# Scores by head in four row tiles, K copied once, and the row maximum subtracted by TensorE in PSUM

## The chip, the cores and the metric

One Trainium2 chip, all 8 NeuronCores, each with 8 of the 64 images and no exchange between them. The metric is device time in microseconds of the slowest core. The profile names the engines PE (TensorE, its weight loads as PEld), DVE (VectorE), ACT (ScalarE), POOL (GpSimd) and SP (SyncE).

## What is computed

Two window attention layers with a group norm ahead of each and a residual around each, on images of 56 x 56 pixels with 128 channels. A window has 7 x 7 = 49 tokens, there are 4 heads of 32 channels. Layer 0 works on the image shifted by 3 pixels and masks pairs of tokens that the shift has brought together; layer 1 adds a relative position bias per head.

```python
x = x + L0(_gn(x), ...)          # shifted windows, attn_mask
x = x + L1(_gn(x), ...)          # rel_bias from bias_table
# each of them, per window:
qkv = xw @ qkv_w + qkv_b
attn = softmax(einsum('whqd,whkd->whqk', q, k) * scale + mask_or_bias)
out = einsum('whqk,whkd->whqd', attn, v) @ proj_w + proj_b
```

Everything is float32. Where the kernel uses the type fp32r for a matmul, it splits the operand into a rounded part and a rest (`xn_hi`, `xn_lo`, `o_hi`, `o_lo`) and adds three products.

## The kernel before

Channels lie on the 128 partitions. A strip is 7 rows of an image: 8 windows, 392 tokens. A core has 64 strips in each of two streams, "A" for layer 0 and "B" for layer 1, which lags by two images. So there are 128 steps; after 16 steps of A alone the streams alternate, and the last 16 are B alone. `walk` calls each engine's `step` with five strips at a time, `before`, `prev`, `cur`, `nxt`, `after`: each engine works on several strips in one step, in the order in which its `step` is written, and semaphores join the engines. There is no scheduler.

In one step TensorE does, in this order: the k and q projections of `nxt` (6 fp32r matmuls, L758 to L761), the output projection of `before` (L820 to L822), attention times values of `prev` (`attend`, L807), values of `nxt` (L792), scores of `nxt` (L768), the transposes of the probabilities of `cur` (L781).

Scores: the 49 queries of a window are the weights, and the moving operand holds K of two heads side by side, each with the other head's channels set to zero, so that 64 channels serve two heads at once. ScalarE makes these two halves of `k_pair` with two copies, `copy_keys` (L512), by a scale that is 1 or 0 (`one_head`). Two windows lie on partitions 0 to 48 and 64 to 112. Two heads (`hp`) share one PSUM bank of `score_banks`.

Softmax: VectorE adds the mask or bias in PSUM (`add_table`, L641 and L647), takes the negated maximum of each row (`row_max`, L653), and adds it to the scores, out to SBUF (`subtract_max`, L662, into `logits`). ScalarE takes the exponential (L498), VectorE the sums (L694) and their inverses (L701), GpSimd multiplies (L454), TensorE transposes, ScalarE copies the result to `probs_t` (L507). GpSimd also makes `xn_lo` (L443) and `o_lo` (L476). An fp32 matmul shows as two records of PE, an fp32r matmul and a transpose as one.

PSUM has eight banks: two of scores (the second also for values, `v_bank`), two of transposes (one also for the output projection, `y_bank`), q, k, and two of attention outputs.

Of the kernel before, what the change touches and what calls it, by code (L numbers as in the profile page):

```python
# [31 lines left out]
N = WS * WS  # L32
WPAD = 64
WINS = SIDE // WS
# [118 lines left out]
def window_attention_layers(nc, x, qkv_w, qkv_b, proj_w, proj_b, bias_rev, mask, ident_in, group_in, out):  # L153
    with ExitStack() as ctx:
# [11 lines left out]
        low_banks = ctx.enter_context(nc.psum_tensor("low_banks", [128, 4, 512], F32))  # L166
        score_banks = low_banks[:, 0:2, :]
        pt_banks = low_banks[:, 2:4, :]
        q_bank, k_bank = [ctx.enter_context(nc.psum_tensor(f"{b}_bank", [128, 512], F32)) for b in ("q", "k")]
        o_banks = ctx.enter_context(nc.psum_tensor("o_banks", [128, 2, 512], F32))  # L170
        v_bank, y_bank = score_banks[:, HP_ORDER[1], :], pt_banks[:, HP_ORDER[0], :]
        stat_cols = k_bank[:, TOK:TOK + 2]
# [14 lines left out]
        one_head = sb("one_head", [128, 2])  # L187
        b_k_pair = {s: sb(f"b_k_pair_{s}", [CH, 2]) for s in "AB"}
# [20 lines left out]
        k_pair = sb("k_pair", [128, WINS, 2, N])  # L209
        v_sb = [sb(f"v_sb{i}", [128, PAIRS, CH]) for i in range(3)]  # L210
        logits = sb("logits", [128, 2, PAIRS, 2, N])
        neg_max = sb("neg_max", [128, 2, PAIRS, 2])
# [30 lines left out]
        head_flags = sem("head_flags")  # L243
# [65 lines left out]

        def stat_copy(act):  # L310
            return lambda phase, s, image: (mean_copy if phase == MEAN else var_copy)(act, s, image)
# [13 lines left out]
        def score_logits(hp):  # L325

            return score_banks[:, hp, 0:PAIRS * 2 * N].rearrange("p (j h k) -> p j h k", h=2, k=N)
# [63 lines left out]
        def _(pool):  # L391
# [73 lines left out]
            def step(u, before, prev, cur, nxt, after):  # L465
# [7 lines left out]
                if prev is not None:  # L473

                    pool.wait_ge(o_hi_done, prev.n + 1)
                    nc.gpsimd.tensor_tensor(o_lo[:, :], o_t[:, :], o_hi[:, :].bitcast(F32), ALU.subtract)\  # L476
                        .then_inc(o_lo_done, 1)
# [6 lines left out]
        def _(act):  # L484
            act.dma_start(group_avg[:, :], group_in).then_inc(group_loaded, 16)
            act.wait_ge(head_flags, 1)
# [5 lines left out]
            def exponentials(st, k):  # L492


                at_least(act, shifted, st.n * 2 + k + 1)
                hp = HP_ORDER[k]
                dst = probs[:, 2 * hp:2 * hp + 2].rearrange("p h j k -> p j h k")[:, :, :, 0:N]
                nc.scalar.activation(dst, logits[:, hp], ACT.Exp).then_inc(exp_done, 1)  # L498
# [10 lines left out]
            def copy_keys(st, odd):  # L509

                at_least(act, k_done, st.n + 1)
                nc.scalar.activation(  # L512
                    k_pair[:, :, odd, :], k_bank[:, 0:TOK].rearrange("p (w k) -> p w k", k=N), ACT.Identity,
                    bias=b_k_pair[st.stream][:, odd:odd + 1], scale=one_head[:, odd:odd + 1]).then_inc(k_copied, 1)
# [6 lines left out]
            act.wait_ge(banks_set, 2)  # L521

            def step(u, before, prev, cur, nxt, after):
# [3 lines left out]
                for half in range(2):  # L527
                    if cur is not None:
                        exponentials(cur, half)
                    if nxt is not None:  # L530
                        copy_keys(nxt, half)
                if nxt is not None:
                    at_least(act, q_done, nxt.n + 1)
                    nc.scalar.activation(q_t[:, :], q_bank[:, 0:TOK], ACT.Identity, bias=b_q_scaled[nxt.stream][:, :],  # L534
                                         scale=SCALE[nxt.stream]).then_inc(q_copied, 1)
# [8 lines left out]
                if prev is not None:  # L544
                    at_least(act, o_done, prev.n + 1)
                    at_least(act, o_lo_done, prev.n)
                    for a in range(2):
                        src = o_banks[:, a, 0:PAIRS * N].rearrange("p (w i j) -> p w i j", i=WS, j=WS)
                        dst = o_t[:, :].rearrange("p (i w a j) -> p w a i j", w=PAIRS, a=2, j=WS)[:, :, a]
                        nc.scalar.activation(dst, src, ACT.Identity, bias=b_qkv[prev.stream][:, 2:3])\  # L550
                            .then_inc(o_copied, 1)
                at_phase(cur, (MEAN, VAR), stat_copy(act), order="BA")
                if prev is not None:
                    at_least(act, o_copied, 2 * prev.n + 2)
                    at_least(act, y_done, prev.n)
                    nc.scalar.copy(o_hi[:, :], o_t[:, :]).then_inc(o_hi_done, 1)  # L556
# [4 lines left out]
        def _(dve):  # L561
            nc.vector.memset(eps[:, :], GN_EPS)
            for h in range(HEADS):
                for odd in range(2):
                    flag = nc.vector.memset(one_head[h * HD:(h + 1) * HD, odd:odd + 1], float(h % 2 == odd))
            flag.then_inc(head_flags, 1)
            nc.vector.memset(k_bank[:, :], 0.0).then_inc(banks_set, 1)
            for b in (q_bank[:, :], o_banks[:, 0, :], o_banks[:, 1, :]):
                nc.vector.memset(b, 0.0)
            nc.vector.memset(low_banks[:, :, :].rearrange("p h c -> p (h c)"), 0.0).then_inc(banks_set, 1)  # L570
# [33 lines left out]
            dve.wait_ge(head_flags, 1)  # L604
            for s in "AB":
                nc.vector.tensor_scalar(b_k_pair[s][:, :], one_head[:, :], b_qkv[s][:, 1:2], None, ALU.mult)
# [23 lines left out]
            def add_table(st, k):  # L630
# [3 lines left out]
                at_least(dve, scores_done, st.n * 2 + k + 1)  # L634
                scores = score_logits(hp)
                if st.stream == "A":
# [3 lines left out]
                    table = bass.AP(table.tensor, table.offset, [table.ap[0], [N, PAIRS - first], [0, 2], [1, N]])  # L640
                    nc.vector.tensor_tensor(scores[:, first:], scores[:, first:], table, ALU.add).then_inc(biased, 1)  # L641
                else:
# [3 lines left out]
                    table = bass.AP(table.tensor, table.offset, [table.ap[0], [0, PAIRS], [N, 2], [1, N]])  # L646
                    nc.vector.tensor_tensor(scores, scores, table, ALU.add).then_inc(biased, 1)  # L647

            def row_max(st, k):
# [3 lines left out]
                nc.vector.tensor_reduce(neg_max[:, hp], score_logits(hp), AX.X, ALU.max, negate=True)\  # L653
                    .then_inc(max_done, 1)

            def subtract_max(st, k):

                hp = HP_ORDER[k]
                at_least(dve, max_done, st.n * 2 + k + 1)
                top = neg_max[:, hp]  # L660
                top = bass.AP(top.tensor, top.offset, [top.ap[0], [2, PAIRS], [1, 2], [0, N]])
                nc.vector.tensor_tensor(logits[:, hp], score_logits(hp), top, ALU.add).then_inc(shifted, 1)  # L662
# [41 lines left out]
            def step(u, before, prev, cur, nxt, after):  # L704
                if cur is not None:
                    sum_probs(cur, 0)
                if after is not None:
                    normalise(after)
                if cur is not None:
                    invert_sums(cur, 0)  # L710
                    sum_probs(cur, 1)
                    invert_sums(cur, 1)
# [8 lines left out]
                at_phase(cur, (CHAN,), lambda phase, s, image: channel_stats(s, image))  # L721
                if before is not None:
                    add_residual(before)
                if nxt is not None:
                    add_table(nxt, 0)
                    row_max(nxt, 0)
                    add_table(nxt, 1)
                    subtract_max(nxt, 0)
                    row_max(nxt, 1)
                    subtract_max(nxt, 1)  # L730
# [5 lines left out]
        def _(pe):  # L736
# [6 lines left out]
            pe.wait_ge(banks_set, 2)  # L743
# [19 lines left out]
            def scores(hp):  # L763

                channels = slice(2 * hp * HD, (2 * hp + 2) * HD)
# [134 lines left out]
```

## Time and profile before

| | us |
|---|---|
| median of 3 runs | 808.82 (808.69 to 810.36) |
| the profiled execution, span of its slowest core (core 2) | 806.7 |
| spans of the 8 cores | 803.0 to 806.7 |
| PE busy | 782.6 |
| DVE busy | 715.4 |
| ACT busy | 715.5 |
| POOL busy | 489.9 |

Busy time is from first to last moment of each instruction, and matmuls overlap each other, so it is less than the sum of the single durations. Mean granted clock of TensorE over the cores: 0.982 to 0.992 of full speed. What a stage costs PE is best read as the time from the start of its first matmul to the start of the next stage's first.

### The profile page before, as it was taken

The page shows a single profiled execution, that of the slowest core. Times are in us where ns is not written, and L with a number is a line of the kernel's source. Part 1 is how long each engine was busy: PE and PEld are TensorE (multiplying, and loading weights), DVE is VectorE, ACT ScalarE, POOL GpSimd, SP SyncE. Part 2 cuts the span into 40 slices and gives each one's busy share as a digit, 9 for nine tenths or more (in the row PEclk, how much of TensorE's full clock was granted, in tenths as well). Part 3 has the DMA queues.
Part 4 walks back from the last instruction along what each step waited for, and adds up shares of the span by engine and source line. Part 5 has one row for each costly group of instructions (what it writes and reads, how often), then busy time and mean ns, then how long its engine had stood idle before and what let it go on. Part 6 is the DMA issues. An engine that isn't in the chain of part 4 may idle for free.

```text
span 806.7 us, 37043 instructions; the slowest of 8 cores (803.0 to 806.7 us)
## 1 busy us (share of the span) xinstructions
PE 782.6 (97%) x15568; PEld 702.3 (87%) x15568; DVE 715.4 (89%) x1738; ACT 715.5 (89%) x1570; POOL 489.9 (61%) x642
## 2 busy tenths in 40 slices
PE   4799999999999999999999999999999999999996
PEld 4689898898998898988888898888889899898994
DVE  4799999999999999999999999998988988988884
ACT  0499999999999999999999999999999999999995
POOL 1266576666765756656666666656666566666563
PEclk9699999999999999999999999999999999999997
DMA  7300110011111011111101111000000000000011
GB/s 219 91 4 3 46 51 25 23 44 44 29 44 44 27 40 38 45 33 45 40 31 45 34 33 48 24 13 23 23 12 24 23 14 22 24 33 32 34 42 42
DMA packets 22317, 30.42 MB, mean 38 GB/s; under 512 B 4823, under 2 KB 21128, under 8 KB 22152
## 3 DMA queue, kind: packets, MB, share of 16 engines
q1 hardware_dynamic: 21032, 27.65, 11.0%
q8 instruction: 124, 2.03, 1.0%
q10 hardware_dynamic: 1120, 0.40, 0.2%
q14 instruction: 41, 0.34, 0.1%
HBM read 15.16 MB, written 12.85 MB: 35 GB/s over the span
## 4 chain that ended last, share of the span: by engine, by line
PE 88%; DVE 4%; ACT 3%; issue 2%; DMA 2%; ACTq 0%; POOL 0%; SPq 0%; POOLq 0%; DVEq 0%
PE low_banks L768 24%; PE low_banks L792 16%; PE low_banks L781 14%; PE o_banks L807 10%; PE k_bank L758 3%; PE q_bank L758 3%; PE low_banks L820 3%; PE q_bank L761 3%; PE k_bank L761 3%; PE low_banks L821 3%; PE k_bank L759 3%; PE q_bank L759 3%; PE low_banks L822 3%; DMA ident<-in_ident 1%; ACT probs L498 1%
## 5 line engine op out<-in xcount | busy, mean ns | idle before, releaser
L454 POOL TENSOR_TENSOR probs<-probs,inv_sums 128x392 f32<-128x392 f32 x256 | 212.4, 852 | 230.8 <-DVE inv_sums L701 230.6
L768 PE MATMUL low_banks<-k_pair,q_t 64*49 64x98 f32 x4096 | 213.2, 251 | 1.0 <-ACT q_t L534 0.2
L768 PEld LDWEIGHTS low_banks<-k_pair,q_t 64*49 64x49 f32 x4096 | 182.5, 121 | 20.3 <-issue 2.5
L476 POOL TENSOR_TENSOR o_lo<-o_t,o_hi 128x392 fp32r<-128x392 f32 x128 | 132.0, 1031 | 54.3 <-ACT o_hi L556 54.3
L507 ACT COPY probs_t<-low_banks 128x392 f32<-128x392 f32 x256 | 112.1, 488 | 45.2 <-PE low_banks L781 45.2
L662 DVE TENSOR_TENSOR logits<-low_banks,neg_max 128x392 f32<-128x392 f32 x256 | 143.5, 561 | 4.4
L653 DVE TENSOR_REDUCE neg_max<-low_banks 128x8 f32<-128x392 f32 x256 | 143.4, 560 | 4.4
L498 ACT ACTIVATE probs<-logits 128x392 f32<-128x392 f32 x256 | 138.1, 540 | 6.0 <-DVE logits L662 4.5
L694 DVE TENSOR_REDUCE sums<-probs 128x8 f32<-128x392 f32 x256 | 138.8, 542 | 3.0
L781 PE MATMUL low_banks<-ident,probs 113*128 113x113 f32 x1024 | 127.8, 268 | 1.5 <-DVE y_t L678 1.4
L443 POOL TENSOR_TENSOR xn_lo<-xn,xn_hi 128x392 fp32r<-128x392 f32 x128 | 121.0, 945 | 12.1 <-ACT xn_hi L538 12.1
L781 PEld LDWEIGHTS low_banks<-ident,probs 113*128 113x128 f32 x1024 | 100.6, 141 | 18.8 <-DVE y_t L678 1.6
L807 PEld LDWEIGHTS o_banks<-probs_t,v_sb 49*32 49x32 f32 x8192 | 86.2, 106 | 32.9 <-issue 32.9
L647 DVE TENSOR_TENSOR low_banks<-low_banks,bias_tab 128x392 f32<-128x392 f32 x128 | 72.8, 569 | 38.4 <-PE low_banks L768 38.0
L807 PE MATMUL o_banks<-probs_t,v_sb 49*32 49x49 f32 x8192 | 103.7, 212 | 0.0
L512 ACT ACTIVATE k_pair<-k_bank,b_k_pair_A,one_head 128x392 f32<-128x392 f32 x128 | 85.0, 665 | 1.8 <-PE k_bank L761 1.8
L512 ACT ACTIVATE k_pair<-k_bank,b_k_pair_B,one_head 128x392 f32<-128x392 f32 x128 | 85.7, 670 | 0.0
L543 ACT COPY v_sb<-low_banks 128x512 f32<-128x512 f32 x128 | 75.4, 589 | 5.3 <-PE low_banks L792 1.0
L792 PE MATMUL low_banks<-w_qkv_A,xn 128*128 128x128 f32 x512 | 75.4, 291 | 0.0
L538 ACT CAST xn_hi<-xn 128x392 fp32r<-128x392 f32 x128 | 66.8, 522 | 9.5 <-DVE xn L627 9.5
L792 PE MATMUL low_banks<-w_qkv_B,xn 128*128 128x128 f32 x512 | 74.1, 288 | 0.0
L556 ACT CAST o_hi<-o_t 128x392 fp32r<-128x392 f32 x128 | 66.6, 520 | 3.5
(108 smaller groups left out, 1304.1 us busy)
## 6 DMA issues: line engine op xcount, KB each, us to landing
out<-y_t SPq DMA_DIRECT2D x64, 196.0 KB, 2.1
xr<-in_x SPq DMA_DIRECT2D x56, 206.5 KB, 2.6
xr<-in_x SPq DMA_DIRECT2D x8, 295.0 KB, 2.9
bias_tab<-in_bias_rev SPq DMA_DIRECT2D x49, 0.8 KB
mask_tab<-in_mask SPq DMA_DIRECT2D x1, 196.0 KB, 5.9
w_qkv_B<-in_qkv_w_B SPq DMA_DIRECT2D x1, 192.0 KB, 6.2
w_qkv_A<-in_qkv_w_A ACTq DMA_DIRECT2D x1, 192.0 KB, 6.4
group_avg<-in_group ACTq DMA_DIRECT2D x1, 64.0 KB, 4.3
```

The costliest lines, as they stand in the source:

```text
L443: nc.gpsimd.tensor_tensor(xn_lo[:, :].rearrange("p (w q) -> p w q", q=N), windows_of(xn[st.parity]), xn_hi[:, :].bitcast(F32).rearrange("p ...
L454: nc.gpsimd.tensor_tensor(heads, heads, inv, ALU.mult).then_inc(probs_done, 1)
L476: nc.gpsimd.tensor_tensor(o_lo[:, :], o_t[:, :], o_hi[:, :].bitcast(F32), ALU.subtract)\
L498: nc.scalar.activation(dst, logits[:, hp], ACT.Exp).then_inc(exp_done, 1)
L512: nc.scalar.activation(k_pair[:, :, odd, :], k_bank[:, 0:TOK].rearrange("p (w k) -> p w k", k=N), ACT.Identity, bias=b_k_pair[st.stream][: ...
L653: nc.vector.tensor_reduce(neg_max[:, hp], score_logits(hp), AX.X, ALU.max, negate=True)\
L662: nc.vector.tensor_tensor(logits[:, hp], score_logits(hp), top, ALU.add).then_inc(shifted, 1)
L694: nc.vector.tensor_reduce(sums[:, 2 * hp:2 * hp + 2, :].rearrange("p h j -> p (h j)"), heads, AX.X, ALU.add).then_inc(sums_done, 1)
L768: last = nc.tensor.matmul(score_banks[half * WPAD:half * WPAD + N, hp, j * 2 * N:(j + 1) * 2 * N], q_t[channels, win * N:(win + 1) * N], k ...
L781: last = nc.tensor.transpose(pt_banks[:, hp, b * 128:b * 128 + PAIR_ROWS], probs[0:PAIR_ROWS, 2 * hp + h2, 2 * pp:2 * pp + 2, :].rearrange ...
L792: last = nc.tensor.matmul(v_bank[:, b * CH:(b + 1) * CH], tokens[:, b * 2 * WPAD:(b + 1) * 2 * WPAD], w[:, 2 * CH:3 * CH], start=True, sto ...
L807: last = nc.tensor.matmul(o_banks[channels, a, block * N:(block + 1) * N], v_sb[st.n % 3][keys, block, channels], probs_t[keys, h // 2, h ...
```

## The change

- `score_banks` becomes four banks, one for each head; each holds 4 window pairs of 49 columns with a pitch of 50 (`KPAD`). q and k projections now go to the two banks of attention outputs, values and the output projection to the two banks of transposes.
- K is copied once, as it is, to `k_t`. A score matmul takes one head and one window: 32 channels, 49 queries, 49 keys. The four heads lie in four row tiles of the array, the two windows of a pair in two column tiles. There are 32 in place of 16.
- VectorE still adds the table and takes the negated maximum (now of type fp32r). TensorE adds it to the scores in PSUM: an identity as weights, and the maximum, repeated 50 times, as moving operand; one matmul of 200 columns for each head. ScalarE's exponential reads PSUM; `logits` is gone.
- The attention output is copied by one instruction in window order; `o_hi` and `o_lo` bring it into row order.
- The order on PE, ACT and DVE is new.

```diff
+        score_banks = ctx.enter_context(nc.psum_tensor("score_banks", [128, HEADS, 512], F32))
+        pt_banks = ctx.enter_context(nc.psum_tensor("pt_banks", [128, 2, 512], F32))
         o_banks = ctx.enter_context(nc.psum_tensor("o_banks", [128, 2, 512], F32))
+        k_bank, q_bank = o_banks[:, 0, :], o_banks[:, 1, :]
+        v_bank, y_bank = pt_banks[:, HP_ORDER[0], :], pt_banks[:, HP_ORDER[1], :]
...
+            def scores(st):
+
+                for j in range(PAIRS):
+                    for half in range(2):
+                        win = 4 * (j // 2) + 2 * half + j % 2
+                        tokens = slice(win * N, (win + 1) * N)
+                        for h in range(HEADS):
+                            channels = slice(h * HD, (h + 1) * HD)
+                            last = nc.tensor.matmul(
+                                score_banks[half * WPAD:half * WPAD + N, h, j * KPAD:j * KPAD + N],
+                                q_t[channels, tokens], k_t[channels, tokens],
+                                start=j == 0, stop=False, skip_group_check=True)
+                last.then_inc(scores_done, 1)
+
+            def subtract_max(st, k):
+
+                hp = HP_ORDER[k]
+                at_least(pe, max_done, st.n * 2 + k + 1)
+                for h in (2 * hp, 2 * hp + 1):
+                    top = neg_max[:, h]
+                    top = bass.AP(top.tensor, top.offset, [top.ap[0], [1, PAIRS], [0, KPAD]])
                     last = nc.tensor.matmul(
...
+                        score_banks[:, h, 0:PAIRS * KPAD].rearrange("p (j k) -> p j k", k=KPAD),
+                        ident_r[:, :], top, start=False, stop=True, skip_group_check=True)
+                last.then_inc(shifted, 1)
...
-                for half in range(2):
-                    if cur is not None:
-                        exponentials(cur, half)
-                    if nxt is not None:
-                        copy_keys(nxt, half)
+                at_phase(prev, (MEAN, VAR), stat_copy(act), order="BA")
                 if nxt is not None:
...
+                    copy_keys(nxt)
+                if cur is not None:
+                    exponentials(cur, 0)
+                if nxt is not None:
+                    copy_queries(nxt)
+                if cur is not None:
+                    exponentials(cur, 1)
...
+                    src = o_banks[:, :, 0:PAIRS * N].rearrange("p a (w q) -> p a w q", q=N)
+                    dst = o_t[:, :].rearrange("p (w a q) -> p a w q", a=2, q=N)
+                    nc.scalar.activation(dst, src, ACT.Identity, bias=b_qkv[prev.stream][:, 2:3])\
+                        .then_inc(o_copied, 1)
```

TensorE in the middle of a step, before: output projection, attention times values, values, scores in two halves, transposes.

```order
L820 MATMUL low_banks<-o_hi,w_proj_hi_B 128x392 [waits o_hi_done,o_lo_done,pt_copied,y_taken]
L821 MATMUL low_banks<-o_hi,w_proj_lo_B 128x392
L822 MATMUL low_banks<-o_lo,w_proj_hi_B 128x392
L807 MATMUL o_banks<-probs_t,v_sb 32x49 [waits o_copied,pt_copied]
L807 MATMUL o_banks<-probs_t,v_sb 32x49 x31
L792 MATMUL low_banks<-w_qkv_A,xn 128x128 [waits shifted]
L792 MATMUL low_banks<-w_qkv_A,xn 128x128 x3
L768 MATMUL low_banks<-k_pair,q_t 49x98 [waits q_copied,k_copied]
L768 MATMUL low_banks<-k_pair,q_t 49x98 x7
L768 MATMUL low_banks<-k_pair,q_t 49x98 [waits v_copied]
L768 MATMUL low_banks<-k_pair,q_t 49x98 x7
L781 MATMUL low_banks<-ident,probs 128x113 [waits probs_done,y_taken]
```

And after, the same stretch of TensorE, from behind the projections; L780 is the identity matmul.

```order
L780 MATMUL score_banks<-neg_max,ident_r 128x200
L780 MATMUL score_banks<-neg_max,ident_r 128x200 [waits max_done]
L780 MATMUL score_banks<-neg_max,ident_r 128x200
L803 MATMUL pt_banks<-w_qkv_B,xn 128x128 [waits v_copied,pt_copied]
L803 MATMUL pt_banks<-w_qkv_B,xn 128x128 x3
L829 MATMUL pt_banks<-o_hi,w_proj_hi_A 128x392 [waits o_hi_done,o_lo_done,y_taken,pt_copied]
L830 MATMUL pt_banks<-o_hi,w_proj_lo_A 128x392
L831 MATMUL pt_banks<-o_lo,w_proj_hi_A 128x392
L818 MATMUL o_banks<-probs_t,v_sb 32x49 [waits pt_copied,v_copied,q_copied,k_copied]
L818 MATMUL o_banks<-probs_t,v_sb 32x49 x31
L767 MATMUL score_banks<-k_t,q_t 49x49 [waits exp_done]
L767 MATMUL score_banks<-k_t,q_t 49x49 x31
```

Values moved from behind the attention matmuls to ahead of the output projection, and the scores, now one block with one wait, follow the attention matmuls.

VectorE around the scores, before (a step of layer 1): table and maximum of the first half, table of the second, then the subtractions between.

```order
L694 TENSOR_REDUCE sums<-probs 128x8 [waits exp_done]
L701 RECIPROCAL inv_sums<-sums 128x8 [waits probs_done,sums_done]
L575 BN_STATS bn_A<-xr 128x6 [waits x_loaded5]
L672 SCALAR_TENSOR_TENSOR x1r<-low_banks,b_proj_A,xr 128x7x56 [waits y_done]
L647 TENSOR_TENSOR low_banks<-low_banks,bias_tab 128x392 [waits bias_in,scores_done]
L653 TENSOR_REDUCE neg_max<-low_banks 128x8 [waits biased]
L647 TENSOR_TENSOR low_banks<-low_banks,bias_tab 128x392 [waits scores_done]
L662 TENSOR_TENSOR logits<-low_banks,neg_max 128x392 [waits max_done]
L653 TENSOR_REDUCE neg_max<-low_banks 128x8 [waits biased]
L662 TENSOR_TENSOR logits<-low_banks,neg_max 128x392 [waits max_done]
```

And after, one step of VectorE with layer 0's mask at its end.

```order
L632 TENSOR_SCALAR xn<-x1r,cur_mean_B,cur_rstd_B 128x8x49 [waits x1_padded,stats_cur_B,v_done]
L685 BN_STATS bn_B<-x1r 128x6 [waits y_taken]
L693 TENSOR_REDUCE sums<-probs 128x8 [waits exp_done]
L700 RECIPROCAL inv_sums<-sums 128x8 [waits probs_done,sums_done]
L693 TENSOR_REDUCE sums<-probs 128x8 [waits exp_done]
L700 RECIPROCAL inv_sums<-sums 128x8 [waits probs_done,sums_done]
L677 SCALAR_TENSOR_TENSOR y_t<-pt_banks,b_proj_B,x1r 128x392 [waits y_stored0,y_done]
L647 TENSOR_TENSOR score_banks<-score_banks,mask_tab 128x2x49 [waits scores_done] x2
L659 TENSOR_REDUCE neg_max<-score_banks 128x8 [waits biased] x2
```

The two subtractions are gone, both tables stand ahead of both maxima, and the normalisation and statistics of other strips stand ahead of the sums.

## Rows read from the trace of the kernel before

**Rows 1.** The page, parts 1 and 2: busy time and shares, granted clock.

```profile
PE 782.6 (97%) x15568; PEld 702.3 (87%) x15568; DVE 715.4 (89%) x1738; ACT 715.5 (89%) x1570; POOL 489.9 (61%) x642
...
PEclk9699999999999999999999999999999999999997
```

**Rows 2.** Waits: engine, output, line, waited for; us in total, times, longest.

```profile
ACT probs_t L507 <- PE low_banks L781: 45.2, 129, 1.5
```

**Rows 3.** Timeline of PE in one step: start us, us, instruction, count.

```profile
402.74 0.43 PE L758 MATMUL k_bank<-xn_hi,w_hi_B 128*128 128x392 f32 x1
...
403.90 0.34 PE L820 MATMUL low_banks<-o_hi,w_proj_hi_A 128*128 128x392 f32 x1
404.08 0.34 PE L821 MATMUL low_banks<-o_hi,w_proj_lo_A 128*128 128x392 f32 x1
...
404.52 0.81 PE L807 MATMUL o_banks<-probs_t,v_sb 49*32 49x49 f32 x64
405.26 1.16 PE L792 MATMUL low_banks<-w_qkv_B,xn 128*128 128x128 f32 x8
406.35 1.67 PE L768 MATMUL low_banks<-k_pair,q_t 64*49 64x98 f32 x32
407.95 0.99 PE L781 MATMUL low_banks<-ident,probs 113*128 113x113 f32 x8
408.71 0.43 PE L758 MATMUL k_bank<-xn_hi,w_hi_A 128*128 128x392 f32 x1
```

**Rows 4.** Timeline of PE: the first k projection and the last.

```profile
24.60 0.67 PE L758 MATMUL k_bank<-xn_hi,w_hi_A 128*128 128x392 f32 x1 [6.95 <-ACT xn_hi L538]
...
786.13 0.43 PE L758 MATMUL k_bank<-xn_hi,w_hi_B 128*128 128x392 f32 x1
```

**Rows 5.** Weight loads: groups by line (busy us, mean ns), then PEld's timeline.

```profile
L768 PEld LDWEIGHTS low_banks<-k_pair,q_t 64*49 64x49 f32 x4096 | 182.5, 121 | 20.3 <-issue 2.5
...
L807 PEld LDWEIGHTS o_banks<-probs_t,v_sb 49*32 49x32 f32 x8192 | 86.2, 106 | 32.9 <-issue 32.9
...
404.52 0.67 PEld L807 LDWEIGHTS o_banks<-probs_t,v_sb 49*32 49x32 f32 x64 [0.25 <-issue]
405.26 0.97 PEld L792 LDWEIGHTS low_banks<-w_qkv_B,xn 128*128 128x128 f32 x8
406.35 1.46 PEld L768 LDWEIGHTS low_banks<-k_pair,q_t 64*49 64x49 f32 x32
```

**Rows 6.** Timeline of DVE in a step of layer 1.

```profile
405.42 0.51 DVE L694 TENSOR_REDUCE sums<-probs 128x8 f32<-128x392 f32 x1
405.95 0.20 DVE L701 RECIPROCAL inv_sums<-sums 128x8 f32<-128x8 f32 x1
...
407.31 0.57 DVE L647 TENSOR_TENSOR low_banks<-low_banks,bias_tab 128x392 f32<-128x392 f32 x1 [0.19 <-PE low_banks L768]
407.92 0.57 DVE L653 TENSOR_REDUCE neg_max<-low_banks 128x8 f32<-128x392 f32 x1
408.40 0.56 DVE L647 TENSOR_TENSOR low_banks<-low_banks,bias_tab 128x392 f32<-128x392 f32 x1
408.87 0.55 DVE L662 TENSOR_TENSOR logits<-low_banks,neg_max 128x392 f32<-128x392 f32 x1
```

**Rows 7.** Timeline of ACT, the middle of a step.

```profile
404.56 0.54 ACT L498 ACTIVATE probs<-logits 128x392 f32<-128x392 f32 x1
405.00 0.66 ACT L512 ACTIVATE k_pair<-k_bank,b_k_pair_B,one_head 128x392 f32<-128x392 f32 x1
405.56 0.58 ACT L534 ACTIVATE q_t<-q_bank,b_q_scaled_B 128x392 f32<-128x392 f32 x1
406.03 0.52 ACT L538 CAST xn_hi<-xn 128x392 fp32r<-128x392 f32 x1
```

**Rows 8.** Timeline of POOL: two products, then the low part.

```profile
405.57 1.66 POOL L454 TENSOR_TENSOR probs<-probs,inv_sums 128x392 f32<-128x392 f32 x2 [1.26 <-DVE inv_sums L701]
407.19 0.94 POOL L443 TENSOR_TENSOR xn_lo<-xn,xn_hi 128x392 fp32r<-128x392 f32 x1
```

More of the change, by code:

```diff
@@ L186, in window_attention_layers @@
         b_proj = {s: sb(f"b_proj_{s}", [CH, 1]) for s in "AB"}
[L187 to L188 removed]
+        ident_r = sb("ident_r", [128, 128], F32R)
         b_q_scaled = {s: sb(f"b_q_scaled_{s}", [CH, 1]) for s in "AB"}
@@ L546, in step @@
                     at_least(act, o_lo_done, prev.n)
[L547 to L554, printed above, removed]
+                    src = o_banks[:, :, 0:PAIRS * N].rearrange("p a (w q) -> p a w q", q=N)
+                    dst = o_t[:, :].rearrange("p (w a q) -> p a w q", a=2, q=N)
+                    nc.scalar.activation(dst, src, ACT.Identity, bias=b_qkv[prev.stream][:, 2:3])\
+                        .then_inc(o_copied, 1)
+                    at_least(act, o_copied, prev.n + 1)
                     at_least(act, y_done, prev.n)
-                    nc.scalar.copy(o_hi[:, :], o_t[:, :]).then_inc(o_hi_done, 1)
+                    nc.scalar.copy(in_rows(o_hi), from_windows(o_t)).then_inc(o_hi_done, 1)
             walk(step)
@@ L561, in _ @@
         def _(dve):
[L562 to L570, printed above, removed]
+            nc.vector.memset(eps[:, :], GN_EPS).then_inc(eps_set, 1)
+            for b in (o_banks, pt_banks, score_banks):
+                nc.vector.memset(b[:, :, :].rearrange("p h c -> p (h c)"), 0.0).then_inc(banks_set, 1)
             def chunk_stats(c):
@@ L761, in project @@
                 return nc.tensor.matmul(bank[:, 0:TOK], w_high[:, cols], xn_lo[:, :], start=False, stop=True)
-            def scores(hp):
-                channels = slice(2 * hp * HD, (2 * hp + 2) * HD)
-                for win in range(WINS):
-                    j, half = place(win)
+            def scores(st):
[16 more added lines that the diff above has]
+                    top = bass.AP(top.tensor, top.offset, [top.ap[0], [1, PAIRS], [0, KPAD]])
                     last = nc.tensor.matmul(
-                        score_banks[half * WPAD:half * WPAD + N, hp, j * 2 * N:(j + 1) * 2 * N],
-                        q_t[channels, win * N:(win + 1) * N],
-                        k_pair[channels, win].rearrange("p h k -> p (h k)"), start=True, stop=True)
-                last.then_inc(scores_done, 1)
+                        score_banks[:, h, 0:PAIRS * KPAD].rearrange("p (j k) -> p j k", k=KPAD),
+                        ident_r[:, :], top, start=False, stop=True, skip_group_check=True)
+                last.then_inc(shifted, 1)
             def transpose_probs(st, k):
```

128 lines of the change are left out of this document (65 added, 63 removed).

## The prediction

> **What bounds the kernel now.** I read the shares of busy time first: PE 97%, VectorE and ScalarE 89% each, GpSimd 61%, and the clock of PE granted in full from the second slice on [rows 1]. Averages don't say who waits, so the list of waits came next. The longest of ScalarE is for the transposed probabilities, 45.2 us in 129 pieces, 0.35 us a step [rows 2]; in the whole list PE itself has no wait that comes back in each step. Then one step in PE's timeline, k projection to k projection: 402.74 to 408.71, that is 5.97 us with no hole [rows 3]. The kernel makes 128 such steps, the first k projection starting at 24.60 and the last at 786.13 [rows 4], so 127 intervals carry the span of 806.7 us. What PE's step costs, start to start [rows 3]: k and q projections 1.16, output projection 0.62, attention times values 0.74, values 1.09, scores 1.60, transposes 0.76. PE is the bound, and an edit pays by what it takes from this sum, as long as no other engine's chain becomes longer than what is left.
>
> **Scores.** Before, 16 matmuls of 98 columns run as 32 records in 1.60 us; two heads share a matmul, and half of the K operand is zero. After, 32 matmuls of 49 columns (64 records) run on a 4 by 2 grid of array tiles. No row shows that form. The nearest is attention times values: also 64 records with 49 moving columns, on 2 by 4 tiles, eight on each tile, and its region takes 0.74 us [rows 3]. The difference is the weight load: 49 columns in place of 32, in the loads' own rows 121 ns against 106 ns [rows 5]. If load and matmul of one tile follow each other, each of the 8 rounds grows by 15 ns, 0.12 us in all: **0.86 us**. The low bound is 0.74 (the load is hidden). The high bound by rows is no overlap beyond what scores have today: their 32 loads spread over 1.46 us, 43 ns each [rows 5], so 64 would take 2.8 us. I take 0.86 since the form with eight tiles is far nearer than the one with two. Gain 0.74 us per step.
>
> **Subtracting the maximum on PE.** Added: 4 fp32r matmuls, 200 moving columns each, weights a 128x128 identity. The fp32r matmuls with 392 columns start 0.18 us apart [rows 3], so columns alone would give 0.09. But each needs a 128-column load, and the eight loads for values spread over 0.97 us of which the last is 0.19: (0.97 - 0.19)/7 = 0.11 us each [rows 5]. I take 4 x 0.11 = **0.45 us**. Low bound 0.36. High bound, if a short fp32r matmul fell to the pace of plain fp32: values take two records of 0.11 for 128 columns, 1.74 ns a column, so 200 columns 0.35 and four of them 1.40 us.
>
> **Values** move from behind the attention matmuls, where the array changes its tiling, to behind other full-array matmuls. 8 x 0.11 = **0.90** in place of 1.09: the 0.19 is the change of tiling there, which the new order does not have, since attention and scores now stand side by side. The change from attention to scores is inside the 0.74.
>
> **PE's sum after:** 1.16 + 0.45 + 0.90 + 0.62 + 0.74 + 0.86 + 0.76 = **5.49 us**, 0.48 less.
>
> **VectorE** loses two subtractions per step. Neighbours on this engine that don't wait for each other start 0.47 to 0.48 us apart (407.92, 408.40, 408.87) [rows 6], so with 0.19 idle in a step now [rows 6] its load falls from 5.78 to about 4.8 us. Hidden before and after, so it pays nothing by itself. But the order is new: both halves of the scores come with one semaphore, then table, table, maximum, maximum, and PE's second pair of identity matmuls waits for the last. By [rows 6]: three starts at 0.48, the last maximum's own 0.56, and 0.05 for each of two handovers (an estimate; a table's end at 407.88 and the maximum that needs it at 407.92 lie 0.04 apart): 2.10 us. PE in that time has the transposes 0.76, projections 1.16 and the first pair 0.22, less 0.07 by which the last score matmul's end lies behind the start of the transposes (1.67 busy in a region of 1.60 [rows 3]): 2.07 us. The two chains are level. With layer 1's full bias table PE waits some hundredths, with layer 0's mask of one window pair it does not. I add 0.03 on average: **5.52 us**.
>
> **ScalarE** loses one key copy: 405.00 to 405.56, 0.56 us [rows 7]. Two half copies of the attention output become one. By the 0.35 idle of [rows 2] its step holds 5.6 us of work now and some 4.9 after. The exponential now reads PSUM rather than SBUF; the q copy, 392 elements from PSUM, takes 0.58 against the exponential's 0.54 [rows 7], so 0.04 either way, hidden. The chain behind the first identity pair is what may bite: exponential, q copy, exponential (0.44 + 0.47 + 0.54 [rows 7]), sum 0.53 and inverse 0.20 [rows 6], GpSimd's product 0.83 [rows 8], four handovers 0.20: 3.2 us, and PE reaches the second half of the transposes 0.22 + 0.90 + 0.62 + 0.74 + 0.86 + 0.38 = 3.7 us later. It holds by 0.5. The score banks are single, and the next scores wait for both exponentials: 1.5 against 2.5 us, safe.
>
> **GpSimd** goes on from that product to the low part of the next normalised strip, 0.94 [rows 8], which the third matmul of the next k projection needs: 3.2 + 1.0 = 4.2 against 3.34 + 0.76 + 0.40 = 4.5 us. It holds by 0.3. Its subtraction for the attention output now reads in window order; it comes right behind, and the output projection that needs it comes a whole set of projections, identity matmuls and values later.
>
> **Startup and tail** (24.6 us, and 20.6 from the last k projection's start [rows 4]) keep their work; zero.
>
> **Sum.** 127 x (5.97 - 5.52) = 57.2, so a span of 749.5; the median stands 2.1 us above the profiled span (808.8 against 806.7). **752 us.**
>
> **A page that speaks against it.** In the rows of attention times values, 64 matmul records lie in 0.81 us and their loads in 0.67 [rows 3, 5]: about 10 ns from start to start. The Trainium skill, TensorE: Matmul & The Clock Gate, section "Wait — 56ns, not 53.3ns?", says that starts never lie closer than some 25 ns however few the columns. By that rule 64 score records alone would take 1.6 us, as long as the 32 do now, and the change would gain nothing there. The trace disagrees at 10 ns.
>
> **Rivals.**
> (1) *Handovers become the bound.* VectorE's table and maximum now span two banks with a pitch of 50, and the chains on VectorE and PE are level, so any 0.1 more on each of its four steps is waited out with the bias table. For it: no slack at all. Against: only every second step has the full table. 0.2 us a step on average: 5.72, 777 us. Still faster.
> (2) *The identity matmuls run at plain fp32's pace* (slower). One mechanism: short fp32r matmuls with a repeated operand are paced by column at 1.74 ns. It decides from 0.48 + 0.45 = 0.93 us for the four, 0.23 each. At its price of 1.40 the step is 6.47 and the time 871 us. Against: every fp32r row runs at 0.18 per 392 columns; but all rows have 392.
> (3) *Small matmuls on four row tiles don't overlap as those on four column tiles do.* Scores today use two tiles at a time and need 43 ns for a record of 98 columns [rows 5]; half the columns at no better overlap is 22 ns, so the region is 63 x 0.022 + 0.13 (from the last start to the next stage) = 1.5 us, the step 6.16, the time 832 us, slower. It decides from 1.34 us. Against: the attention row. The page's rule above would put it at 857 us.
> (4) *The change does less than it says*: scores at 1.3 us and everything else as summed, no difference.
>
> **Chances.** Forecast 0.62; rival 1 0.22; rival 2 0.08; rival 3 0.04; rival 4 0.02; another slowing 0.02. Faster by over 0.2% (about what a measurement of this kernel can tell from no change): 0.84; same 0.02; slower 0.14. The range: below, scores at 0.74 with no waits, 5.37 us, 733; I stop at 737, since both would have to hold. Above, rival 1 with twice its price, 5.85, 793 us. 737 to 795 leaves out rivals 2 and 3 and little else.
>
> **What would show it.** In the profile after: the step between k projections 5.5 us (5.4 to 5.6); scores' region 0.86; identity matmuls 0.11 apart; values' region 0.90; PE's wait for the maximum near zero, and in layer 1's steps only; VectorE and ScalarE under 90% busy with waits for PE. I am wrong if the identity matmuls lie over 0.2 us apart, if the score region passes 1.3, or if PE shows a wait of 0.1 or more in each step for the maximum, the exponential or the transposes' input.

## The result, and the profile after

The changed kernel takes **865.38 us** (median of 4 runs, 864.32 to 866.78), beside 808.86 us for the kernel before in the same comparison: ratio 1.0695, 95% interval 1.068 to 1.0711. It is 7% slower; 752 us, and faster, was predicted. In some runs the cores of one die show a lower clock than the others and take longer, and ratios leave such runs out.

The head of the page after, to be read against [rows 1]:

```profile
span 863.3 us, 45987 instructions; the slowest of 8 cores (848.8 to 863.3 us)
...
PE 764.0 (88%) x20176; PEld 700.1 (81%) x20176; DVE 603.3 (70%) x1471; ACT 630.6 (73%) x1314; POOL 485.4 (56%) x642
...
q8 instruction: 161, 2.64, 1.3%
...
PE 79%; issue 10%; DVE 4%; POOL 3%; DMA 2%; ACTq 0%; ACT 0%; SPq 0%; POOLq 0%; DVEq 0%
```

Every engine is less busy than before, TensorE too (782.6 us then). No engine has become the bound; a tenth of the last chain is "issue", time in which the engine waited for nothing that the profile shows. The list of waits (engine, output and line, what ended the wait: us in total, times, longest) says where:

```profile
ACT probs_t L518 <- PE pt_banks L792: 105.5, 83, 3.1
DVE score_banks L653 <- PE score_banks L767: 69.6, 62, 2.7
DVE score_banks L647 <- PE score_banks L767: 69.5, 60, 2.9
...
PE score_banks L767 <- issue: 59.6, 43, 2.1
...
PE pt_banks L792 <- issue: 11.6, 10, 1.5
```

VectorE and ScalarE wait for PE, and PE, in the middle of its scores or right behind them, for nothing visible: 53 times, 71.2 us. Two stretches of PE's timeline show a step without such a wait and one with it (start, us, what, and in brackets the idle time before):

```profile
404.48 0.84 PE L767 MATMUL score_banks<-k_t,q_t 32*49 32x49 f32 x64
405.25 0.99 PE L792 MATMUL pt_banks<-ident,probs 113*128 113x113 f32 x8
406.01 0.43 PE L754 MATMUL o_banks<-xn_hi,w_hi_B 128*128 128x392 f32 x1
...
407.17 0.58 PE L780 MATMUL score_banks<-neg_max,ident_r 128*128 128x200 f32 x4
407.59 1.08 PE L803 MATMUL pt_banks<-w_qkv_B,xn 128*128 128x128 f32 x8
408.42 0.43 PE L829 MATMUL pt_banks<-o_hi,w_proj_hi_A 128*128 128x392 f32 x1
408.69 0.34 PE L830 MATMUL pt_banks<-o_hi,w_proj_lo_A 128*128 128x392 f32 x1
408.86 0.34 PE L831 MATMUL pt_banks<-o_lo,w_proj_hi_A 128*128 128x392 f32 x1
409.14 0.81 PE L818 MATMUL o_banks<-probs_t,v_sb 49*32 49x49 f32 x64
409.88 0.84 PE L767 MATMUL score_banks<-k_t,q_t 32*49 32x49 f32 x64
```

Start to start: scores 0.77, transposes 0.76, k and q 1.16, identity matmuls 0.42, values 0.83, output projection 0.72, attention 0.74. That is 5.40 us, against 5.49 in the prediction. And 15 us earlier:

```profile
389.09 0.81 PE L818 MATMUL o_banks<-probs_t,v_sb 49*32 49x49 f32 x64
389.83 0.82 PE L767 MATMUL score_banks<-k_t,q_t 32*49 32x49 f32 x62
392.55 0.29 PE L767 MATMUL score_banks<-k_t,q_t 32*49 32x49 f32 x2 [1.90 <-issue]
392.77 0.99 PE L792 MATMUL pt_banks<-ident,probs 113*128 113x113 f32 x8
393.53 0.42 PE L754 MATMUL o_banks<-xn_hi,w_hi_B 128*128 128x392 f32 x1
...
394.07 0.53 PE L757 MATMUL o_banks<-xn_lo,w_hi_B 128*128 128x392 f32 x1
394.39 0.53 PE L754 MATMUL o_banks<-xn_hi,w_hi_B 128*128 128x392 f32 x1
394.72 0.53 PE L755 MATMUL o_banks<-xn_hi,w_lo_B 128*128 128x392 f32 x1
395.05 0.53 PE L757 MATMUL o_banks<-xn_lo,w_hi_B 128*128 128x392 f32 x1
```

PE stops after 62 of 64 score records, 1.90 us long. What follows it runs with 0.33 us between the starts of fp32r matmuls instead of 0.18. The busy times by stretch (PE, PEld, DVE, ACT, POOL, then granted clock, DMA share, GB/s) give the reason:

```profile
389.00:392.50 3.50, 1.65 (x127) 1.37 (x126) 1.19 (x3) 1.92 (x4) 3.46 (x4) 1.00 0.31 75
393.80:397.20 3.40, 3.40 (x15) 3.40 (x15) 1.95 (x5) 2.28 (x6) 0.00 (x0) 0.50 0.02 5
403.80:409.30 5.50, 5.50 (x183) 5.12 (x190) 4.41 (x12) 4.86 (x12) 3.56 (x5) 1.00 0.27 78
```

After the idle time the granted clock was 0.50, the level of 1.2 GHz, for 3.40 us. In the trace of before no such stretch begins within the 127 intervals; here 20 do, 75.1 us in all, and each begins during a stop of 1.3 to 2.1 us without a releaser or within 2 us of its end. (In both traces a stretch from the startup reaches up to 10 us into the first steps; it is not counted here or below.)

**The sum.** The intervals between first k projections average 6.42 us (6.00 before), and 51 of 127 are shorter than 5.7 us. Against 5.50, the point below which a quarter of them lie, 127 x 0.92 = 117 us are lost. PE's waits without releaser, 71.2 us, and half of the 75.1 us at half clock, 37.5, an estimate, make 109.

**Where the waits stand.** If PE's records (matmuls, loads and its queue's own instructions, 41,275 in this trace) are counted from the first, 52 of the 54 idle times of PE above 0.5 us within the steps stand at the same place of the count modulo 256 (the remainder after division by 256; give or take one or two, as a load and its matmul are two records). These 52 are all that have no releaser. The DMA queue called "instruction" carried 161 packets of 16 KB (2.64 MB), and 41,275 / 161 = 256.4; before, 124 packets for 31,808 records, 256.5. So a packet brings 256 of PE's instructions, and the stops keep step with the packets. Around the stop above, the DMA view of 389.0 to 390.5 shows this queue's single packet:

```profile
GB/s 0 0 0 0 0 0 0 0 0 0 0 0 0 0 0 0 0 437 0 0 0 0 0 0 0 0 0 0 0 0 0 0 0 0 0 0 0 0 0 0
...
q8 instruction: 1, 0.02, 5.4%
```

It began at 389.65 (the 18th of 40 slices), took 1.30 by its record, and PE went on at 392.55, 1.6 us after it had landed. Over the stops above 0.5 us, PE resumed 2.2 to 2.9 us after the start of the latest packet and 1.2 to 1.6 us after its landing. Small stops included, the timing sorts all block ends of this trace: at the 58 where PE stopped, the packet had landed 0.7 us or less before PE got there, or not yet; at the 102 others it had landed 1.0 us or more before. In the trace of before it was always 1.8 us or more, and 4.3 in the middle. No packet was asked for far ahead: each began 0.5 us or more (1.2 in the middle) after PE had passed the end of the block before. The change raises the stream from 248.5 to 322.5 instructions a step: scores are 128 in place of 64 (an fp32 matmul is two records of PE and two of PEld), the identity matmuls 8. And it sets attention and scores side by side, 256 instructions in 1.5 us.

The Trainium skill, Runtime: NRT & Kernel Launch, section "Instruction fetch mechanics", says that an engine's instructions come in 16 KiB blocks of 256 by a DMA queue of its own, which the packets here agree with. It also says that crossing a block's end is mostly hidden, since instructions are issued more slowly than they are fetched. By that rule the step would have stayed at 5.5 us; the trace disagrees, with 71 us of waits.

### The profile page after: what moved, and what is told of

Same layout as the page of the kernel before. It is cut to its first block, busy times and chain, and to the rows that moved or that the text cites. A ratio compares the mean times of both kernels' runs of the same rounds, so it can differ in the third digit from the quotient of the medians.

```text
span 863.3 us, 45987 instructions; the slowest of 8 cores (848.8 to 863.3 us)
## 1 busy us (share of the span) xinstructions
PE 764.0 (88%) x20176; PEld 700.1 (81%) x20176; DVE 603.3 (70%) x1471; ACT 630.6 (73%) x1314; POOL 485.4 (56%) x642
## 3 DMA queue, kind: packets, MB, share of 16 engines
q8 instruction: 161, 2.64, 1.3%
## 4 chain that ended last, share of the span: by engine, by line
PE 79%; issue 10%; DVE 4%; POOL 3%; DMA 2%; ACTq 0%; ACT 0%; SPq 0%; POOLq 0%; DVEq 0%
PE pt_banks L792 13%; PE pt_banks L803 13%; PE score_banks L767 11%; PE o_banks L818 10%; PE score_banks L780 7%; PE o_banks L754 6%; PE o_banks L757 6%; PE o_banks L755 5%; PE pt_banks L829 3%; PE pt_banks L831 2%; PE pt_banks L830 2%; POOL probs L464 1%; DMA ident<-in_ident 1%; DVE sums L693 1%; POOL o_lo L486 1%
## 5 line engine op out<-in xcount | busy, mean ns | idle before, releaser
L518 ACT COPY probs_t<-pt_banks 128x392 f32<-128x392 f32 x256 | 114.7, 487 | 113.8 <-PE pt_banks L792 105.5
L767 PE MATMUL score_banks<-k_t,q_t 32*49 32x49 f32 x8192 | 116.9, 217 | 59.9 <-issue 59.6
L767 PEld LDWEIGHTS score_banks<-k_t,q_t 32*49 32x49 f32 x8192 | 95.4, 119 | 73.8 <-issue 65.3
L508 ACT ACTIVATE probs<-score_banks 128x392 f32<-128x392 f32 x256 | 129.6, 506 | 30.3 <-PE score_banks L780 26.3
L792 PE MATMUL pt_banks<-ident,probs 113*128 113x113 f32 x1024 | 137.1, 278 | 14.5 <-issue 11.6
L659 DVE TENSOR_REDUCE neg_max<-score_banks 128x8 fp32r<-128x392 f32 x256 | 131.5, 555 | 0.0
L792 PEld LDWEIGHTS pt_banks<-ident,probs 113*128 113x128 f32 x1024 | 108.0, 149 | 22.9 <-issue 15.2
L780 PEld LDWEIGHTS score_banks<-neg_max,ident_r 128*128 128x128 f32 x512 | 86.4, 206 | 3.0 <-DVE neg_max L659 1.1
L780 PE MATMUL score_banks<-neg_max,ident_r 128*128 128x200 f32 x512 | 86.3, 291 | 0.8 <-DVE neg_max L659 0.8
L559 ACT COPY v_sb<-pt_banks 128x512 f32<-128x512 f32 x128 | 77.5, 606 | 1.5 <-PE pt_banks L803 1.1
```

What stands on the lines that cost most here:

```text
L508: nc.scalar.activation(probs[:, 2 * hp:2 * hp + 2, :, 0:N], score_logits(hp), ACT.Exp)\
L518: nc.scalar.copy(dst, src).then_inc(pt_copied, 1)
L659: nc.vector.tensor_reduce(neg_max[:, 2 * hp:2 * hp + 2, :], score_logits(hp), AX.X, ALU.max, negate=True)\
L767: last = nc.tensor.matmul(score_banks[half * WPAD:half * WPAD + N, h, j * KPAD:j * KPAD + N], q_t[channels, tokens], k_t[channels, tokens] ...
L780: last = nc.tensor.matmul(score_banks[:, h, 0:PAIRS * KPAD].rearrange("p (j k) -> p j k", k=KPAD), ident_r[:, :], top, start=False, stop=T ...
L792: last = nc.tensor.transpose(pt_banks[:, hp, b * 128:b * 128 + PAIR_ROWS], probs[0:PAIR_ROWS, 2 * hp + h2, 2 * pp:2 * pp + 2, :].rearrange ...
```

## The experiments

Theory (**supply**): the stream outruns the supply of instructions. Rivals: the identity matmuls and the handovers they need cost more than counted; or the small matmuls stall for a reason of the array itself. Times are medians; the kernel before stood at 808.1, 808.6 and 807.9 us in the three comparisons. The table behind the experiments sets all but the first side by side.

**1. The kernel before, with attention's matmuls issued twice.** More instructions, nothing of the change.

```diff
-                for block in range(PAIRS):
+                for block in 2 * tuple(range(PAIRS)):
```

> The kernel before, with all attention times values matmuls issued twice in a row (the second set writes the same values again). Nothing of the change is in it: no row tiles, no identity matmul, no new order. It adds 128 TensorE instructions to some 245 of a step. Theory (instruction fetch: TensorE's stream comes in blocks of 256 instructions, and in the changed kernel two blocks never take less than 8.3 us): the step's own work is 5.97 + 0.74 = 6.71 us, which gives 903 us; two sets of attention matmuls in a row put 512 instructions into about 7.5 us, so stalls of up to 1 us without any releaser appear, all at one position modulo 256 of the stream, the granted clock falls after some of them, and the time is 925 to 980 us. Rivals (the row tiles stall, or a handover of the score banks does): no stalls, 903 us.

1030.41 us (1014.2 to 1034.85). The four runs spread by 2% and the profiled one is the slowest of them, so no ratio is given, and the trace serves for the places of the waits above all. They came, in a kernel whose own trace had none:

```profile
PEld o_banks L807 <- issue: 104.3, 173, 2.1
PE o_banks L807 <- issue: 65.0, 45, 2.0
```

All 51 that have no releaser and exceed 0.5 us stood at one place of the count modulo 256. Waits of this kind need nothing of the change. A step has 376.5 instructions here, and a quarter of the steps are under 6.57 us, which makes 57 per us. The size, over 1000 in place of 925 to 980, was missed: the steps of this trace hold some 170 us at 1.2 GHz, most of it in stretches of 6.8 us and not 3.4, more than I had allowed for. Why they are longer here is open.

**2. The changed kernel with half of attention** (even windows only, 258.5 instructions a step).

```diff
-                    for a in range(2):
+                    for a in range(1):
```

> The changed kernel without half of the attention times values matmuls (the odd windows' output is left out, so its output is not the reference's). Row tiles, identity matmuls, order and all waits are as in the changed kernel; a step has 258 TensorE instructions in place of 322. Theory of instruction fetch: no stalls ahead of or inside the scores, clock 0.98 or more, step 5.0 to 5.2 us, 690 to 710 us. Rivals (row tiles, or handover of the score banks): the stalls of 1.4 to 2 us in every fourth or fifth step stay, 815 us or more.

761.28 us (760.86 to 762.04), ratio 0.9425, 0.9409 to 0.9441. Attention's 0.37 us a step are worth some 47 us; 104 went. The waits without releaser fell from 73 to 20 us and the slow clock from 75 to 7. They did not vanish, and 690 to 710 was wrong: at about 5.3 us a step other waits end last, as experiment 6 shows.

**3. The changed kernel without the identity matmuls**; the exponential waits for the maximum itself, and nothing is subtracted.

```diff
-                at_least(act, shifted, st.n * 2 + k + 1)
+                at_least(act, max_done, st.n * 2 + k + 1)
...
-                if cur is not None:
-                    subtract_max(cur, 0)
-                    subtract_max(cur, 1)
```

> The changed kernel without the identity matmuls: the maximum is computed but not subtracted. A step has 314 TensorE instructions and 0.42 us less work. Theory of instruction fetch: 314 instructions need about as long as 322, so the stalls stay, grow longer, and the time falls by less than 25 us, 840 to 865 us. Rival (my second rival in the prediction, the identity matmuls are what costs): 812 us or less, with the stalls gone or fewer.

820.28 us (819.77 to 821.29), ratio 1.0154, 1.0139 to 1.0169. That is 45 us less than the changed kernel, 0.35 a step, a little less than the 0.42 that they take in the timeline. The rival that they carry the loss falls, since the waits stay:

```profile
PEld score_banks L767 <- issue: 71.9, 45, 2.3
PE score_banks L767 <- issue: 65.6, 42, 2.2
```

The time is 20 us below the 840 to 865 of the theory, which had allowed for less than 25 us of gain, and 8 above the rival's 812. The waits decide: the steps hold 76.6 us of them with eight instructions fewer, 72.8 with all.

**4 and 5. bf16 for one of the two groups of small matmuls.** bf16 (bfloat16, two bytes a number) needs one pass, so half the instructions: 258.5 a step in both. In 4, values and transposed probabilities are rounded to bf16, in 5 q and K.

```diff
+BF16 = mybir.dt.bfloat16
-        v_sb = [sb(f"v_sb{i}", [128, PAIRS, CH]) for i in range(3)]
+        v_sb = [sb(f"v_sb{i}", [128, PAIRS, CH], BF16) for i in range(3)]
-        probs_t = sb("probs_t", [128, 2, 2, 2, 2, N])
+        probs_t = sb("probs_t", [128, 2, 2, 2, 2, N], BF16)
```
```diff
-        q_t = sb("q_t", [128, TOK])
-        k_t = sb("k_t", [128, TOK])
+        q_t = sb("q_t", [128, TOK], BF16)
+        k_t = sb("k_t", [128, TOK], BF16)
```

> The changed kernel with values and transposed probabilities rounded to bfloat16 (less exact than the reference's float32), so that each attention matmul is one pair of instructions and not two. 258 TensorE instructions in a step, all matmuls of the changed kernel kept. Theory of instruction fetch: no stalls, clock 0.98 or more, attention's region falls from 0.74 to about 0.4, 680 to 710 us. Rivals: the stalls stay, 810 us or more.

760.86 us (760.67 to 762.06), ratio 0.942, 0.9406 to 0.9434: the same as experiment 2 at the same count, though nothing is left out. Too high for the expectation, as there, and the waits without releaser, expected to go, were 41.3 us, 30 of them at block ends.

> The changed kernel with q and k rounded to bfloat16 (less exact), so that each score matmul is one pair of instructions: the score burst is halved, the attention burst stays whole, 258 TensorE instructions in a step as in the two runs with half or bfloat16 attention. Theory of instruction fetch: about their time, 745 to 775 us, a few short stalls left, all at the same position modulo 256 as before. Rivals: if the four row tiles as such stall, the stalls stay at over 60 us in all and the time over 800 us.

775.7 us (770.42 to 777.17), ratio 0.9584, 0.9543 to 0.9625, just above the expected 745 to 775. The waits left are not few: 45.4 us, 36 of them at block ends.

**6. bf16 for both groups**, 194.5 instructions a step (the two diffs above together).

> The changed kernel with both bfloat16 roundings: 194 TensorE instructions in a step. Theory of instruction fetch: no stall without a releaser is left, the clock stays at 0.98 or more, and the step is set by the chain exponential, sum, product, low part: 5.1 to 5.3 us, 685 to 715 us. Rivals: stalls stay.

**741.29 us** (740.46 to 744.31), ratio 0.9178, 0.9146 to 0.9209, the fastest of all. The scores no longer wait without a releaser. What PE waits for instead is named by the list of waits:

```profile
PE pt_banks L793 <- DVE y_t L678: 37.2, 60, 1.4
PE pt_banks L793 <- DVE x1r L672: 34.6, 47, 1.8
```

The transposes share a bank with the output projection and wait until VectorE's residual has read it: 0.57 us a step, on PE's path. It keeps the time above the 685 to 715 expected; that next bound, not the supply, was sized wrongly. The slow clock came here too, for 20.5 us in six stretches, each at or behind stops of 1.3 to 1.8 us that end with VectorE's residual. So stops of another origin cost clock as well.

**7. The kernel before, with experiment 4's bf16**, as the control.

> The kernel before with values and transposed probabilities rounded to bfloat16, the control for the best run so far: what the rounding alone gives. TensorE had no hole, so the step falls by what the attention region falls, about 0.3 us: 5.65 us, 765 to 775 us, no stalls. If so, the change on top of it is worth only about 1%; if the kernel before has its own next bound, 780 us or more.

795.82 us (794.98 to 797.01), ratio 0.9846, 0.9828 to 0.9864. The 13 us are an eighth of what the same edit gave the changed kernel (105). The expected 765 to 775 was missed, and the other case, 780 or more by a next bound, came. The waits tell why it gave no more, a wait for ScalarE's q copy taking PE's place as the bound:

```profile
PE low_banks L769 <- ACT q_t L535: 33.5, 109, 0.7
```

**8. The changed kernel with the output projection between attention and scores**, to part the two dense stages.

```diff
-                at_phase(prev, (MEAN, VAR), stat_copied(pe))
-                if before is not None:
-                    project_outputs(before)
...
                     attend(prev)
+                at_phase(prev, (MEAN, VAR), stat_copied(pe))
+                if before is not None:
+                    project_outputs(before)
```

> The changed kernel with the output projection moved in between attention and scores on TensorE: all instructions stay, 322 in a step, but the two bursts of 128 no longer touch. Theory of instruction fetch: the mean demand stays, only the densest stretch is thinner by 0.6 us, so the stalls become shorter but don't go: 825 to 855 us. If the adjacency alone (the change from one tiling to another, or the handover of the score banks) made the stalls, they go and the time is below 780 us.

915.08 us (914.59 to 927.36), ratio 1.1318, 1.1297 to 1.1338: slower than the changed kernel, and outside what I had expected. A quarter of its steps are under 5.88 us, 0.38 above the changed kernel's, so the new order costs by itself; and the waits stay, now 66.4 us in 46 at the scores. That the two stages stand side by side is not what makes the waits. Whether more room between them would help was not tried.

**9. Experiment 6 with attention and scores both issued twice over**: bf16, but the changed kernel's 322.5 instructions.

```diff
-                for j in range(PAIRS):
+                for j in 2 * tuple(range(PAIRS)):
...
-                for block in range(PAIRS):
+                for block in 2 * tuple(range(PAIRS)):
```

> The changed kernel with the bf16 operands of the run before it (q, k, values and transposed probabilities), but attention and scores both issued twice over, the second time on top of the first. That makes TensorE's stream as long as the changed kernel's, 322.5 instructions a step instead of 194.5, with single-pass bf16 matmuls instead of the two passes of fp32; nothing else of the changed kernel's waits is different. With bf16 alone, no wait without a releaser stood before the scores, and the time was 741 us. Theory (the number of instructions in a short time outruns their supply, whatever they compute): the waits without a releaser come back at the scores and attention, 40 or more of 1 to 2.5 us, all at the same place of the stream counted in blocks of 256, with slow-clock stretches behind them, and the time is 835 to 870 us. Rival (fp32 matmuls with four row tiles stall by themselves, and bf16 cured that): no such waits; the second copies add what the first cost in the timeline, 0.23 and 0.45 us, less the 0.3 that the transposes wait now: 5.7 to 5.9 us a step, 770 to 800 us.

850.27 us (847.21 to 854.97), ratio 1.0527, 1.0481 to 1.0574. This separates the count from the kind of matmul. The waits are back at the same place, 49 of 57 above 0.5 us at the same count modulo 256 as in the changed kernel (the other eight have a releaser):

```profile
404.10 0.67 PE L819 MATMUL o_banks<-probs_t,v_sb 49*32 49x49 bf16 x64
404.70 0.63 PE L768 MATMUL score_banks<-k_t,q_t 32*49 32x49 bf16 x57
407.53 0.22 PE L768 MATMUL score_banks<-k_t,q_t 32*49 32x49 bf16 x7 [2.21 <-issue]
```

By the list of waits:

```profile
PE score_banks L768 <- issue: 63.6, 41, 2.3
```

The rival's 770 to 800 falls. Whether the matmuls are fp32 or bf16 does not matter, their number does.

**10. The kernel before with both bf16 edits** (`k_pair` in place of `k_t`), the control for experiment 6.

> The kernel before, with q, K, values and transposed probabilities in bf16 (152.5 instructions a step of TensorE's stream): the control for the 741 us that the changed kernel gives with the same four tiles in bf16. With values and probabilities alone in bf16 it stood at 796 us, PE waiting for ScalarE's q copy in most steps. Theory (freed of the supply of instructions, the change itself pays): this kernel stays bound by ScalarE and VectorE, which it loads with the second key copy and the subtraction, 780 to 800 us, so that the change is worth 40 us or more at equal types. Rival (the gain was only the smaller types): 760 us or less.

749.6 us (749.14 to 749.9), ratio 0.9274, 0.9259 to 0.929. I had expected 780 to 800; what came is the rival's case, 760 or less. So with the supply out of the way the change is worth 749.6 to 741.3 us, 1%, and most of experiment 6's gain is that of the smaller type. There both kernels stand at other waits, this one at ScalarE's copies (51.9 us for `v_sb`, 13.9 for `q_t`, against the scores).

Side by side (without experiment 1, whose runs spread), from the traces, in the order of the rate. "Step" is the quarter point of the 127 intervals (a quarter are shorter), a step with few or no stops; the rate is the count by that step; the last two are PE's idle time that nothing in the profile ends, and the time at 1.2 GHz, both within the steps.

| kernel | instructions a step | step | per us | no releaser, us | slow clock, us |
|---|---|---|---|---|---|
| before, both bf16 (10) | 152.5 | 5.35 | 29 | 7.0 | 13.7 |
| before, attention bf16 (7) | 184.5 | 5.79 | 32 | 2.9 | 0 |
| after, both bf16 (6) | 194.5 | 5.30 | 37 | 0.6 | 20.5 |
| before | 248.5 | 5.97 | 42 | 0.0 | 0 |
| after, half attention (2) | 258.5 | 5.31 | 49 | 20.3 | 6.8 |
| after, attention bf16 (4) | 258.5 | 5.31 | 49 | 41.3 | 10.2 |
| after, scores bf16 (5) | 258.5 | 5.31 | 49 | 45.4 | 30.7 |
| after, projection between (8) | 321.5 | 5.88 | 55 | 87.8 | 88.7 |
| after | 322.5 | 5.50 | 59 | 72.8 | 75.1 |
| after, both bf16, twice (9) | 322.5 | 5.32 | 61 | 80.6 | 81.9 |
| after, no identity (3) | 314.5 | 5.14 | 61 | 76.6 | 85.3 |

The kernels fall in three groups: up to 42 instructions per us nearly nothing (the 7.0 of experiment 10 are 150 gaps that average 0.05 us), at 49 some 20 to 45 us, from 55 on 73 to 88. Part of the waits at 49 (in experiment 4, 69 that average 0.16 us, 11 us in all) do not stand at a block's end; what they are is open.

## Why the prediction was wrong

- **The step that failed** is none of the terms but the sum over them: it took PE's rate to be set by the array and by the other engines. The part "Scores" doubled the number of records and costed them by the array alone (0.86 us). Their instructions have to be brought in as well, and at 322.5 a step that supply is late 53 times in 128 steps. It costs 71 us of stops and, by the clock, some 37 more: the step averaged 6.42 us, not 5.52. No rival named it; only the unnamed "another slowing", with 0.02, left room for it.
- **Scores**: 0.77 us, inside 0.74 to 0.86. Rival 3 (no overlap on row tiles, 832 us) is wrong: the 64 records lie in one 0.84 us row, 10 to 12 ns from start to start. By the Trainium skill, TensorE: Matmul & The Clock Gate, section "Wait — 56ns, not 53.3ns?", starts never lie closer than some 25 ns; this form disagrees, as attention's does. (With the 1.6 us that the prediction works out by that rule its sum is 846 us, not the 857 given there.)
- **Identity matmuls**: 0.42 us for the four, 0.45 predicted; experiment 3 prices them at 0.35, though its waits differ a little too. Rival 2 gave 871 us, near the 865 measured, by a mechanism that is wrong: they lie 0.11 apart, not 0.35. A time that fits is no evidence for its cause.
- **Values and output projection**: 0.83 and 0.72 against 0.90 and 0.62, together 0.03 more. Values lost more than the 0.19. The output projection now comes behind fp32 matmuls, and 0.27 lie between its first two starts (408.42, 408.69), where behind k and q it was 0.18 (403.90, 404.08 in [rows 3]). The step to attention did not change: 0.28 from the last projection matmul now (408.86 to 409.14), 0.26 before, where attention began at 404.52:

```profile
404.26 0.34 PE L822 MATMUL low_banks<-o_lo,w_proj_hi_A 128*128 128x392 f32 x1
```

- **VectorE and PE level** (rival 1): PE's wait for the maximum is 1.9 us in the whole run, by the view of that line. The wait of 0.03 a step was not there.
- **ScalarE, GpSimd**: PE's waits for ScalarE's key and q copies and for GpSimd's product don't appear among the large ones; their chains held, as predicted.
- **Startup and tail**: first k projection 24.8, last 840.2, 23.1 us from there to the end of the span against 20.6; 2.5 us were missed. The undisturbed step, 5.4 to 5.5, was right; 127 of 5.5 would have made 749 (24.8 + 698.5 + 23.1 + 2.1). That is an estimate: no run has the fp32 form without the stops.

## What to carry to other kernels

Count TensorE's instructions per microsecond beside its columns. Here about 42 went unnoticed and 49 did not; small fp32 matmuls count four each (two loads, two passes), bf16 ones two. Where PE has "issue" waits in the middle of a run of like matmuls, look at their place modulo 256 and at the instruction queue's packets, and ask for fewer instructions, not for cheaper ones. Price a change of form by a control at equal type: of the 67 us that experiment 6 gains, 58 belong to the type and some 8 to the change.

## What the runs showed of the hardware that I had not expected

- PE stops of up to 2.1 us (2.3 in experiment 9) where a 16 KB instruction packet has only just been asked for: PE resumes 1.2 to 1.6 us after it landed. Why it was not asked for earlier was not tried.
- In the changed kernel the 256 instructions of attention and scores take 1.5 us, but from one block end to the next no less than 3.0 us went by, and 8.1 over two blocks. Since each packet began 0.5 us or more after the block end before it, a block that PE runs through quickly finds its successor not yet there; the mean rate alone does not tell.
- A stop can be paid twice: behind 20 of the 53 stops the granted clock fell to 0.50, as in the stretch shown, where for 3.40 us fp32r matmuls of 392 columns stood 0.33 us apart, not 0.18. Experiment 6 shows the same at stops that end with VectorE.
